# A decoder layer: the sorted rows cleared in an earlier stage, and constant rows written by transfer

**Trace summary.** The page is one execution under the profiler, slowest core; times in us unless marked ns, Lnnn a source line. Parts: engine busy times, 40 slices in busy tenths (PEclk is TensorE's granted clock), DMA queues, the critical chain, the costliest instruction groups (busy, mean ns, idle before and its releaser), DMA issues. The chain is left out here.

```text
span 3248.3 us, 53991 instructions
## 1 busy us (share of the span) xinstructions
PE 3033.4 (93%) x19362; PEld 2119.9 (65%) x19362; DVE 2146.0 (66%) x4980; ACT 1627.7 (50%) x2781; POOL 733.2 (23%) x853
## 2 busy tenths in 40 slices
PE   4899999999999988988999985999999999999999
PEld 3566666666666643444444434888999999888887
DVE  3777777777777776777788854444666666555543
ACT  2455555555555544455666652333666666433332
POOL 2222222222222211333444420640000000111100
PEclk8899999999999988899999997999999999999999
DMA  4333344333443334778877726882666666766542
GB/s 106 74 71 72 75 84 84 76 72 78 85 81 71 65 77 118 236 232 254 250 222 224 200 82 222 292 298 103 251 243 243 243 243 243 266 229 216 195 134 78
DMA packets 252191, 527.05 MB, mean 162 GB/s; under 512 B 33544, under 2 KB 117256, under 8 KB 246808
## 3 DMA queue, kind: packets, MB, share of 16 engines
q1 hardware_dynamic: 217672, 356.46, 39.7%
q0 software_dynamic: 24176, 146.69, 12.9%
q10 hardware_dynamic: 10080, 20.45, 1.7%
HBM read 294.82 MB, written 130.55 MB: 131 GB/s over the span
## 5 line engine op out<-in xcount | busy, mean ns | idle before, releaser
L536 ACT ACTIVATE d_probs<-d_e 128x512 f32<-128x512 f32 x768 | 417.3, 596 | 419.7 <-PE d_e L816 277.0
L2107 DVE TENSOR_TENSOR f_w_lo<-f_raw,f_w_hi 128x1536 fp32r<-128x1536 f32 (+1 forms) x205 | 349.9, 1707 | 272.0 <-ACT f_w_hi L2053 272.0
L664 DVE CUSTOM_DVE_ANT_0 d_m<-d_m,d_mask_w 128x256 f32<-128x256 f32 x1024 | 402.6, 455 | 70.8 <-PE d_m L839 69.5
L1277 ACT ACTIVATE c_probs<-d_e 128x512 f32<-128x512 f32 x512 | 282.5, 607 | 241.9 <-PE d_e L1486 241.7
L1382 DVE TENSOR_REDUCE c_mx<-d_m 128x1 f32<-128x512 f32 x512 | 321.0, 674 | 110.5 <-PE d_m L1476 109.9
L2300 PE MATMUL f_bank<-f_xh,f_w_hi 128*128 128x512 f32 (+2 forms) x1640 | 341.5, 330 | 22.6 <-DVE f_w_lo L2107 20.5
L2053 ACT CAST f_w_hi<-f_raw 128x1536 fp32r<-128x1536 f32 (+1 forms) x205 | 295.5, 1441 | 126.0 <-PE f_bank L2318 112.0
L2300 PE MATMUL f_bank<-f_xh,f_w_lo 128*128 128x512 f32 (+2 forms) x1640 | 338.7, 329 | 0.0
L2300 PE MATMUL f_bank<-f_xl,f_w_hi 128*128 128x512 f32 (+2 forms) x1640 | 338.6, 329 | 0.0
L2300 PEld LDWEIGHTS f_bank<-f_xh,f_w_hi 128*128 128x128 f32 (+1 forms) x1640 | 263.3, 184 | 56.9 <-issue 23.0
L2300 PEld LDWEIGHTS f_bank<-f_xl,f_w_hi 128*128 128x128 f32 (+1 forms) x1640 | 259.0, 185 | 27.7
(11 more groups left out here) (200 smaller groups left out, 5149.4 us busy)
## 6 DMA issues: line engine op xcount, KB each, us to landing
f_raw<-weights_in SPq DMA_DIRECT2D x88, 768.0 KB, 5.2
d_q_st<-d_q_tr SPq DMA_DIRECT2D x128, 256.0 KB, 5.3
x_sorted_scratch<-c_zrow ACTq DMA_DIRECT2D x6, 3328.0 KB, 15.3
f_rows_in<-x_sorted_scratch SPq DMA_DIRECT2D x78, 256.0 KB, 3.1
y_sorted_scratch<-f_acc SPq DMA_DIRECT2D x78, 256.0 KB, 2.5
d_x_sb<-x_in SPq DMA_DIRECT2D x64, 256.0 KB, 4.1
d_q_st<-d_q_tr SPq DMA_DIRECT2D x128, 128.0 KB, 5.0
c_k_st<-c_kh SPq DMA_DIRECT2D x128, 128.0 KB, 3.4
```

Source lines behind the costliest of these rows:

```text
L536: a.activation(probs[:, g % PSLOTS, gi, :], e_ps[e % 2][:], ACT.Exp, scale=HD ** -0.5).then_inc(e_free[e % 2], 1)
L664: ins = v.tensor_tensor_reduce(half, half, mask_w[:], 1.0, LOWEST, ALU.add, ALU.max, mx[:, h % 2, br, first + a, t:t + 1])
L1277: a.activation(probs[g % PSLOTS][:, j, :], e_ps[e % 2][:], ACT.Exp, scale=XROWS ** -0.5).then_inc(e_free[e % 2], 1)
L2107: v.tensor_tensor(w_of(w_lo, u), raw_of(u), w_of(w_hi, u).bitcast(F32), ALU.subtract).then_inc(w_lo_done, 1)
```

**Starting point.**

- time, median of 3 runs: 3253.93 us (3241.05 to 3255.05)
- time of the profiled execution: 3250.15 us
- its span: 3248.3 us
- TensorE matmul busy: 3033.4 us (93%)
- VectorE busy: 2146.0 us (66%)
- ScalarE busy: 1627.7 us (50%)
- GpSimd busy: 733.2 us (23%)
- SyncE's queue (q1): 356.46 MB in 217672 packets
- ScalarE's queue (q10): 20.45 MB in 10080 packets

**Computes.**

```python
x = x + _L0_attn_ref(_layernorm(x), wq, wk, wv, wo, lambda_q1, lambda_k1, lambda_q2, lambda_k2)
x = x + _L0_xattn_ref(_layernorm(x), ctx_2048, ctx_2048)
x = x + _L0_ffn_ref(_layernorm(x), gate_w, w_gate, w_up, w_down, sw_gate, sw_up, sw_down, shared_gate_w)

# differential attention: two softmaxes over the same values
aw = softmax(q1 @ k1.T * scale + causal) - lam_full * softmax(q2 @ k2.T * scale + causal)
# cross attention: 8 heads over the rows of each sequence
qk = einsum('bdm,bdn->bmn', qh, kh) * scale
ret = einsum('bmn,bcn->bcm', softmax(qk), vh)
# experts: top 2 of 8
moe_out = einsum('besh,bse->bsh', expert_out, combine)
```

**Change tried.** SyncE issues 78 transfers of 128 rows each, three in each of the first 26 half sequences of differential attention, at slots 0, 2 and 4; their source is the zero half of mask_w, 128 numbers wide, repeated four times for a row. The six transfers of ScalarE and the tile zrow are gone. The rows of ones in the keys' stack are no longer written by VectorE (32 partitions) but by a transfer of two partitions from a tile of ones, ahead of each of the first three stacks of keys. At the start of cross attention the first rows are loaded ahead of the first context. The copies of the expert table stay where they were.

```diff
@@ differential_attention, sync
+        def clear_rows(i):
+            sp.dma_start(rows(x_sorted, i).rearrange("p (r c) -> p r c", c=P),
+                         mask_w[:, 0:P].unsqueeze(1).to_broadcast([P, D // P, P])).then_inc(cleared, 16)
+
         def step(j, q):
             h, b = j + AHEAD, batch_out(j)
+            if 0 <= j < TILES * TE // P // 3 and q in (0, 2, 4):
+                if j == q == 0:
+                    sp.wait_ge(fills_v, 4)
+                clear_rows(3 * j + q // 2)
...
-        return step, lambda: sp.wait_ge(x1_stored, B * 16 * NT + 1)
+        def finish():
+            sp.wait_ge(x1_stored, B * 16 * NT + 1)
+            sp.wait_ge(cleared, TILES * TE // P * 16)
+
+        return step, finish
@@ cross_attention
-    zrow = sb("zrow", [P, D], F32)
-    ones = sb("ones", [P, 32], F32)
+    ones = sb("ones", [P, 64], F32)
@@ cross_attention, sync, stack
             if which == 1:
                 sp.wait_ge(st_used, n + 1)
                 sp.sem_inc(passed, 1)
-                if n < 2:
+                if n < 3:
                     bank, u = seam.place[seam.last_proj]
                     sp.wait_ge(m_full[bank], u + 1)
-                if n < 3:
                     sp.wait_ge(seam.st_used, seam.halves - 2 + n)
-                    sp.wait_ge(ones_rows, n + 1)
+                    sp.wait_ge(fills, 3)
+                    sp.dma_start(k_st[n][96:98, :, :].rearrange("p h (a c) -> p (h a) c", c=64).bitcast(F32),
+                                 ones[:]).then_inc(ones_rows, 16)
...
-        bank, u = seam.place[seam.last_rows]
-        sp.wait_ge(seam.t_full[bank], u + 1)
-        load_context(0)
         for k in range(2):
             bank, u = seam.place[(*seam.last_item, k)]
             sp.wait_ge(seam.t_full[bank], u + 1)
         load_rows(0)
+        bank, u = seam.place[seam.last_rows]
+        sp.wait_ge(seam.t_full[bank], u + 1)
+        load_context(0)
@@ cross_attention, gpsimd
             if b == 0 and q == 1:
-                g.memset(zrow[:], 0.0).then_inc(gw_step, 1)
                 g.memset(flat(gw[:]).bitcast(F32), 0.0).then_inc(gw_step, 1)
-                pool.wait_ge(gw_step, 2)
+                pool.wait_ge(gw_step, 1)
@@ cross_attention, scalar
-        def clear_rows(i):
-            act.wait_ge(gw_step, 2)
-            act.dma_start(x_sorted.rearrange("(i r p) d -> i p r d", p=P, i=SLOTS_IN)[i],
-                          zrow[:].unsqueeze(1).to_broadcast([P, 2 * TILES // SLOTS_IN, D])).then_inc(set_up, 16)
...
-            if q == 2 and 0 <= b < SLOTS_IN:
-                clear_rows(b)
@@ cross_attention, vector
-        def ones_row(i):
-
-            if i < 2:
-                bank, u = seam.place[seam.last_proj]
-                dve.wait_ge(m_full[bank], u + 1)
-            else:
-                dve.wait_ge(seam.st_used, seam.halves)
-            v.memset(flat(k_st[i][:]).bitcast(F32)[96:128, :], 1.0).then_inc(ones_rows, 1)
...
-            if b == -AHEAD and q in (0, 4):
-                ones_row(q // 4)
-            if b == 0 and q == 0:
-                ones_row(2)
```

More of the change, by code:

```diff
@@ L139, with differential_attention @@
 PREPARED = 16 * (2 * len(expert_pieces()) + E)
-def differential_attention(nc, ctx, memory, x, w_qkv, w_o, lambdas, rope, ident, causal, x1):
+def differential_attention(nc, ctx, memory, x, w_qkv, w_o, lambdas, rope, ident, causal, x1, weights, w_exp, x_sorted, prepared):
     H, AHEAD, ROPES, QS = 2 * B, 3, 6, 6
@@ L230, in differential_attention @@
     rec_step, attn_ready = sem("rec_step"), sem("attn_ready")
-    x1_stored = sem("x1_stored")
+    x1_stored, cleared = sem("x1_stored"), sem("cleared")
     passed = sem("passed")
@@ L1211, in router_hi_part @@
             act.wait_ge(set_up, 16)
-            act.wait_ge(gw_step, 2)
+            act.wait_ge(gw_step, 1)
             a.copy(gw[:, :, 0:16], gw_raw[:]).then_inc(gw_step, 1)
@@ L1324, in step @@
                 query_hi_part(b + 3)
-        return step, lambda: act.wait_ge(set_up, 16 + 16 * SLOTS_IN)
+        return step, lambda: None
     def vector(dve):
@@ L1333, in vector @@
             dve.nop().then_inc(xn_ready[k], NT)
-        def ones_row(i):
-            if i < 2:
-                bank, u = seam.place[seam.last_proj]
-                dve.wait_ge(m_full[bank], u + 1)
-            else:
-                dve.wait_ge(seam.st_used, seam.halves)
-            v.memset(flat(k_st[i][:]).bitcast(F32)[96:128, :], 1.0).then_inc(ones_rows, 1)
         def router_lo_part():
-            dve.wait_ge(gw_step, 3)
+            dve.wait_ge(gw_step, 2)
             v.tensor_tensor(gw[:, :, 16:32], gw_raw[:], gw[:, :, 0:16].bitcast(F32), ALU.subtract).then_inc(gw_step, 1)
@@ L1472, in score_by_query @@
                 if n < 3:
-                    pe.wait_ge(ones_rows, n + 1)
+                    pe.wait_ge(ones_rows, 16 * n + 16)
             s, u = PLACE[n, i]
@@ L1517, in sum_probs @@
             for j in range(4):
-                ins = mm(l_ps[32 * j:32 * j + 32, :], ones[:], probs[g % PSLOTS][:, j, :],
+                ins = mm(l_ps[32 * j:32 * j + 32, :], ones[:, 0:32], probs[g % PSLOTS][:, j, :],
                          start=(c == 0), stop=(c == XC - 1))
@@ L1531, in logits @@
         def logits(n):
-            pe.wait_ge(gw_step, 4)
+            pe.wait_ge(gw_step, 3)
             pe.wait_ge(t_free, PLACE["logits", n, 0][1] + 1)
@@ L1619, in memory_map @@
         **layout(first["wo_hi"], [("l_sb", 4096), ("o_sb", 4096), ("x2_sb", 4096), ("x3n", 4096)]),
-        "tr_hi": first["tr_hi"], "tr_lo": first["tr_lo"], "x1r_sb": first["x1_sb"], "zrow": first["part"],
+        "tr_hi": first["tr_hi"], "tr_lo": first["tr_lo"], "x1r_sb": first["x1_sb"],
         "gw": first["v_sb"] + 8192, "lg_t": first["mask_w"], "lg2": first["mask_t"],
-        **layout(first["rot_s"], [("nm", 512), ("nm_t", 512), ("gw_raw", 256), ("mx", 256), ("ones", 128), ("stats", 96),
+        **layout(first["rot_s"], [("nm", 512), ("nm_t", 512), ("gw_raw", 256), ("mx", 256), ("ones", 256), ("stats", 96),
                                   ("mv", 32), ("rstd", 16), ("shift", 8)])}
@@ L1667, in attention @@
         first_map, second_map = memory_map(-(-nc.sbuf_base // 32) * 32)
-        first, seam = differential_attention(nc, ctx, first_map, x, w_qkv, w_o, lambdas, rope, ident, causal, x1)
+        first, seam = differential_attention(nc, ctx, first_map, x, w_qkv, w_o, lambdas, rope, ident, causal, x1,
+                                              weights, w_exp, x_sorted, prepared)
         second = cross_attention(nc, ctx, second_map, seam, x1, context, router, x2, x3, xt, logits, weights, w_exp,
```

**Outcome.** The kernel now needs 1.2% less time.

| | before | changed |
|---|---|---|
| time, median of 4 runs each | 3250.6 us (3241.05 to 3255.05) | 3212.2 us (3204.99 to 3216.96) |
| profiled execution | 3250.15 us | 3204.99 us |

The ratio is 0.9884 (95% interval 0.9853 to 0.9915): faster by 38 us, between 28 and 48 us. The profiled execution of the changed kernel is the fastest of its four, so the two traces differ by 45 us where the medians differ by 38 us.

A forecast was written before the change was run, and what follows sets the result against it. The prediction took TensorE to bound both stages, differential and cross attention. It summed 3253.9 - 38 (clears) - 4 (seam) + 3 (late transfers), with the later context load as nothing, to about 3215 us, within 3198 to 3238 us.

The forecast's parts named there:

- The main cause: Cross attention: six clears share DMA engines with the stacked queries' transfers; TensorE waits 22.2 us, its clock drops, some 16 us.
- the seam: Between differential and cross attention: three VectorE memsets of 3.5 us become small transfers; TensorE once waits 6.9 us; minus 4 us.
- the load order: Start of cross attention: the first context load goes behind the first row load; counted as nothing.
- The charge of 3 us: Differential attention: the clears' packets are shorter, a quarter of a row each; plus 3 us for transfers that arrive late.
- the clears' term: Cross attention: waits and lower clock both go when the clears leave; minus 38 us.
- The feared case: Differential attention: 78 clears in the queue of stacks and maxima each cost TensorE 1 us; 78 us, about 3290 us.

**Why the prediction was right.**

The forecast was 3215 us, 39 us less than before, within 3198 to 3238 us; measured were 3212.2 us, 38 us less.

**The main cause** is as forecast: six transfers of 3328 KB, which cleared the sorted rows, ran beside the transfers that stack the queries for cross attention. With the clears moved alone, the kernel went from 3253.03 to 3217.65 us, ratio 0.9889. Before, TensorE waited 22.2 us in five waits for stacked queries and came back from one of 6.6 us at a granted clock of 0.50; after, none of these waits is left and the clock is 1.00. The Trainium skill, "TensorE: Matmul & The Clock Gate", section "Loop structure matters more than you think", says that a loop whose matmuls wait for a transfer loses the full clock; the trace agrees, with 0.50 after the wait of 6.6 us.

**The size of the term**, 38 us, was reckoned from the matmuls in a window with clears and in a later one without, as 22 us of waits and 16 us of lower clock. It held: the ratio of the clears moved alone gives 36 us (29 to 43 us), the traces 34.5 us between the first and the last second-score matmul of cross attention. In the trace of the kernel before the waits are 22.2 us and the half speed after the five gaps costs 14.4 us, an estimate from the granted clock behind each. It could be read off one stage because the same stage ran later without the clears and with everything else.

**What the forecast left open is what about the clears hurts.** It named the DMA engines that clears and stacks share, and they are full (share 1.05 and 0.99) around the wait of 6.6 us. But the volume was not it: the same 20 MB in 78 pieces of 256 KB, from the same queue in the same stage, gave 3218.4 us, at a higher DMA share (0.83 against 0.78) and without a wait for the stacks. It took a burst of this size at this moment: the same six transfers issued three slots later gave 3225.07 us. At their old place, slot 2 of a sequence's eight, five of the six clears fell on the issues of the stack that TensorE needed next, and SyncE took 6.89 to 8.48 us for four issues that take 2.53 us alone. The Trainium skill, "DMA: Bandwidth & Descriptors", section "Issuing engines are not separate DMA queues", says that transfers started by different engines run on the same 16 DMA engines and interleave; the trace agrees, and adds that one engine's burst also holds up the issuing engine of the other.

**The step that was off is the seam.** The forecast took 4 us for three VectorE memsets of 3.5 us between the two stages, from one wait of TensorE of 6.9 us for a maximum. Of that wait 4.9 us are still there, for most of it was not the memset. VectorE's instructions before, in order of time: the first memset ends at about 1192.0 us, and VectorE then waits 1.67 us more for the first rows' load; it is the second and the third memset that TensorE waits out.

```profile
1188.55 3.47 DVE L1342 MEMSET c_k_st<- 32x4096 f32 x1 [0.91 <-PE d_m L839]
1193.69 1.33 DVE L1351 BATCH_NORM_STATS2 c_stats<-c_x_sb 128x6 f32<-128x512 f32 x2 [1.67 <-DMA c_x_sb<-x_scratch]
...
1200.09 3.47 DVE L1342 MEMSET c_k_st<- 32x4096 f32 x1 [0.91 <-issue]
...
1310.40 3.47 DVE L1342 MEMSET c_k_st<- 32x4096 f32 x1 [0.91 <-issue]
```

TensorE's waits in the same trace behind those two, in order of time:

```profile
1204.54 0.50 PE L839 MATMUL d_m<-d_k_st,d_q_st 48*128 48x256 f32 x4 [1.54 <-DVE d_mx L664]
...
1314.65 0.70 PE L1476 MATMUL d_m<-c_k_st,c_q_st 96*128 96x512 f32 x1 [3.10 <-DVE c_mx L1382]
```

After the change VectorE still waits for the rows' load at that place:

```profile
1185.18 1.53 DVE L1346 BATCH_NORM_STATS2 c_stats<-c_x_sb 128x6 f32<-128x512 f32 x2 [3.87 <-DMA c_x_sb<-x_scratch]
```

The 2.0 us by which the named wait shrank go in part to the load order: with the memsets gone and the old order put back that wait was 6.20 us, against 5.29 us with the new order timed beside it. So the waits that the memsets had made are 1.54 and 3.10 us, 4.6 us together and near the 4 us of the forecast, but from other rows than it named; that the size came out is luck. With the clears left in place, the ones rows by transfer and the new load order gave 11 us (7 to 15 us) by the times, more than that; with the clears moved they could not be told from nothing (ratio 0.9889 without them, 0.9884 and 0.9881 with them). The traces give them 5.4 us with the clears in place and 4.6 us with the clears moved, between the first and the last second-score matmul of cross attention. What they give ahead of that is not settled; that they are the smaller part of the 38 us is.

**The charge of 3 us** for transfers that arrive late in differential attention was not needed. By the traces it made up for the clears' term, which was some 3 us too large, so that the sum fits the time better than its terms do. TensorE has no wait for a transfer between 200 and 1136 us after the change, and no cost of the clears shows in the time of that stage: 1069 to 1074 us in the four profiles with them, 1070 to 1076 us in the four without. The feared case, in which each of the 78 transfers makes TensorE wait, did not come: TensorE waited for no transfer, and the clears land in 4.5 us (median).

**The load order**, counted as nothing, is nothing in the time: put back, the kernel took 3206.54 us, against 3211.12 us with the new order timed beside it, and the intervals of the ratios overlap.

**What to carry to other kernels.**

A large transfer that no engine waits for can still set the pace, if it is issued just ahead of transfers that the bottleneck needs next; look at the slot in which it falls, not at the mean share of the DMA engines. Before moving such work to another stage, split it or shift it: here pieces in place gave nearly as much as the move. And a wait on an engine is priced by what that engine was doing when the wait ended, not by the longest instruction inside it.

**What the runs showed of the hardware that was not expected.**

- A transfer instruction's own duration on the issuing engine grows with another engine's burst: four stack transfers of SyncE went from 2.53 to 8.48 us while ScalarE's clear of 3328 KB was in flight. A delay of this kind shows as a longer issue of SyncE, and not as a wait of SyncE. A long issue alone does not point to another engine, though: in differential attention of the kernel before, where ScalarE issues no clear, single stack issues of SyncE took up to 2.16 us (0.59 us at least).
- A mean DMA share of 0.96 (the six clears shifted by three slots) went with 918 matmuls in 162 us at full clock, and one of 0.78 (the kernel before) with 791: the share did not tell which kernel had room.
- The 78 clears of the changed kernel read 512 bytes at a time, so that SyncE's queue has 41574 packets more than before (259246 against 217672) for 20.6 MB; TensorE's rows in differential attention show no trace of it.
